# Parts of the softmax shift on GpSimd from the sixth row on, and tile 0's queries split first

## What was changed

From the sixth row of the order on (`POOL_ROWS = 5`), VectorE makes only the row's maximum, into one of two buffers; GpSimd negates it and makes the three parts, and TensorE's `shift_rows` waits for GpSimd. These rows' shift has another slot. At the start, the queries of tile 0 are split ahead of those of tiles 1 to 3 with a semaphore of their own, and 4 instead of 12 filling matmuls follow the keys' transposes.

```diff
--- before.py
+++ after.py
@@ -51,7 +51,7 @@
 ROWS = (0, 1, 2, 3, 4, 6, 8, 10, 12, 14, 15, 13, 11, 9, 7, 5)
 AT = {i: n for n, i in enumerate(ROWS)}
 GROUPS = ((0, 3, 2, 1), (0, 1, 2, 3))
-WARM_START, WARM_PREP, WARM_MAX, WARM_ROWS = 16, (0, 0, 2, 4, 12, 0, 0, 0, 0, 12), 6, 7
+WARM_START, WARM_PREP, WARM_MAX, WARM_ROWS = 16, (0, 0, 2, 4, 12, 0, 0, 0, 0, 4), 6, 7
 SHARE = 1.0
 LEAD = 12
 PREP_STEPS = 10
@@ -62,6 +62,7 @@
 V_TURN = LAG + 1
 LAST_V = 1
 Q_RING = 3
+POOL_ROWS = 5
 
 
 class Uses:
@@ -171,7 +172,9 @@
         lo, s, last = max_window(i)[0], first_slot(i), first_slot(i) + HB * (i + 1) - 1
         q = max(lo - 6, first_slot(ROWS[n - Q_RING + 1]) if n >= Q_RING else 0)
         put("q", (i,), [("A", q)])
-        put("shift", (i,), [("A", s - max(2, 2 * lead(i) // 3))])
+        put("shift", (i,), [("A", s - max(2, lead(i) // 2 + 1 if n >= POOL_ROWS else 2 * lead(i) // 3))])
+        if n >= POOL_ROWS:
+            put("parts", (i,), [("A", max_window(i)[1] - 1)])
         put("finish", (ROWS[n - 1],), [("A", s + 3), ("A", min(s + 5, last)), ("A", min(s + 9, last)), ("A", min(s + 13, last))])
     put("finish", (ROWS[-1],), [("P", 0, 0, e) for e in (0, 1, 3, 5)])
     put("prep", (1,), [("A", n) for n in (0, 1, 3, 5, 6, 8, 9, 10, 11, 13)])
@@ -254,7 +257,7 @@
             return {2: [("xT", STAGE_A, *at)], 3: [("proj", *at, 0)], 4: [("proj", *at, 1)], 9: [("kT", *at)]}.get(step, [])
         if chain == "sim":
             return [("sim",)] if step == 1 else []
-        if chain == "split":
+        if chain in ("split", "parts"):
             return []
         if chain == "gate":
             stage = FFN_STAGE[at[0]]
@@ -415,7 +418,7 @@
         after_q = sb("after_q", [P, PT_RING * GN + 4 * D + GN])
         qT = after_q[:, 0:Q_RING * HJ * HALF].bitcast(BF16).rearrange("p (r n) -> p r n", r=Q_RING)
         m_part = sb("m_part", [P, HJ, HALVES, GT + 1])
-        m = sb("m", [P, H])
+        m = sb("m", [P, 2, H])
         m_rest = sb("m_rest", [P, 2, H])
         probs = sb("probs", [P, P_RING, GN])
         o_sb = sb("o_sb", [P, GN])
@@ -518,10 +521,12 @@
         var_ready, rstd_ready, xn_ready, xnT_ready = (
             sem(n) for n in ("var_ready", "rstd_ready", "xn_ready", "xnT_ready"))
         x_inv_ready = sem("x_inv_ready")
+        row_max, shift_ready = sem("row_max"), sem("shift_ready")
         misc_ready = sem("misc_ready")
         sim_sq_ready, sim_var, sim_pow, sim_ready = (
             sem(n) for n in ("sim_sq_ready", "sim_var", "sim_pow", "sim_ready"))
         gates_exp = sem("gates_exp")
+        q0_ready = sem("q0_ready")
         proj_copied, turned, kparts_ready, kT_ready, qparts_ready, qT_ready = (
             sem(n) for n in ("proj_copied", "turned", "kparts_ready", "kT_ready", "qparts_ready", "qT_ready"))
         mx_ready, mx_free, m_ready = sem("mx_ready"), sem("mx_free"), sem("m_ready")
@@ -727,9 +732,23 @@
                 after(last)
                 pool.tensor_tensor(qp[:, :, :, 2 * PARTS, :], over, qp[:, :, :, PARTS, :], ALU.subtract).then_inc(qparts_ready, 1)
 
+            def shift_parts(i):
+
+                n = AT[i] - POOL_ROWS
+                own, left = m[:, n % 2, :], m_rest[:, 1, :]
+                mp = q_parts[i // GT][:, i % GT, :, QK_ROWS:ST_ROWS]
+                pool.wait_ge(row_max, n + 1)
+                after(pool.tensor_scalar(own, own, -1.0, None, ALU.mult))
+                after(pool.tensor_copy(mp[:, :, 0], own))
+                after(pool.tensor_tensor(left, own, mp[:, :, 0], ALU.subtract))
+                after(pool.tensor_copy(mp[:, :, 1], left))
+                pool.tensor_tensor(mp[:, :, 2], left, mp[:, :, 1], ALU.subtract).then_inc(shift_ready, 1)
+
             for place in places():
                 for chain, at, step in SIDE.get(place, ()):
-                    if chain == "prep" and step == 5:
+                    if chain == "parts":
+                        shift_parts(*at)
+                    elif chain == "prep" and step == 5:
                         pool.wait_ge(turned, at[0] + 1)
                         split_keys(*at)
                         split_queries(*at)
@@ -1030,7 +1049,10 @@
                             for j in range(HJ)], ident_b[:, :])
 
             def q_transposes(i):
-                pe.wait_ge(qparts_ready, i // GT + 1)
+                if i == 0:
+                    pe.wait_ge(q0_ready, 1)
+                else:
+                    pe.wait_ge(qparts_ready, i // GT + 1)
                 turn_q(("qT", i), i)
 
             def max_scores(i, u):
@@ -1062,7 +1084,10 @@
 
             def shift_rows(i):
 
-                pe.wait_ge(m_ready, AT[i] + 1)
+                if AT[i] < POOL_ROWS:
+                    pe.wait_ge(m_ready, AT[i] + 1)
+                else:
+                    pe.wait_ge(shift_ready, AT[i] - POOL_ROWS + 1)
                 turn_q(("shift", i), i)
 
             def scores(i, slot):
@@ -1410,7 +1435,8 @@
                 elif step == 5 and g == 0:
                     dve.wait_ge(turned, 1)
                     split_keys(0)
-                    split_queries(0)
+                    split_queries(0, 1, q0_ready)
+                    split_queries(1, GT, qparts_ready)
 
             def add_bias(g, half):
                 if g == 0 and half == 0:
@@ -1451,18 +1477,20 @@
                 after(dve.tensor_tensor(kp[:, :, 2:PRODUCTS:PARTS, :], wide(over, 2), wide(kp[:, :, 1, :], 2), ALU.subtract))
                 dve.tensor_copy(k_parts[:, :, 1, 0:QK_ROWS], k_parts[:, :, 0, 0:QK_ROWS]).then_inc(kparts_ready, 1)
 
-            def split_queries(g):
-                qp = q_parts[g][:, :, :, 0:QK_ROWS].rearrange("p t h (n d) -> p t h n d", d=HD)
+            def split_queries(first, past, done):
+
+                qp = q_parts[0][:, :, :, 0:QK_ROWS].rearrange("p t h (n d) -> p t h n d", d=HD)
                 q, over = qkv[:, :, 0:D].rearrange("p t (h d) -> p t h d", d=HD), rest[:, :, 0:H, :]
                 wide = lambda src: src.rearrange("p h (o d) -> p h o d", o=1).broadcast_to([P, H, PARTS, HD])
-                for t in range(GT):
+                ts = slice(first, past)
+                for t in range(first, past):
                     last = dve.tensor_copy(qp[:, t, :, 0:PARTS, :], wide(q[:, t, :, :]))
                 after(last)
-                after(dve.tensor_tensor(over, q, qp[:, :, :, 0, :], ALU.subtract))
-                for t in range(GT):
+                after(dve.tensor_tensor(over[:, ts, :, :], q[:, ts, :, :], qp[:, ts, :, 0, :], ALU.subtract))
+                for t in range(first, past):
                     last = dve.tensor_copy(qp[:, t, :, PARTS:2 * PARTS, :], wide(over[:, t, :, :]))
                 after(last)
-                dve.tensor_tensor(qp[:, :, :, 2 * PARTS, :], over, qp[:, :, :, PARTS, :], ALU.subtract).then_inc(qparts_ready, 1)
+                dve.tensor_tensor(qp[:, ts, :, 2 * PARTS, :], over[:, ts, :, :], qp[:, ts, :, PARTS, :], ALU.subtract).then_inc(done, 1)
 
             def max_reduce(i, u):
                 r, j0, nj, k0, nk, piece = max_units(i)[u]
@@ -1474,11 +1502,20 @@
 
             def shift_parts(i):
                 dve.wait_ge(mx_free, MX_BASE[AT[i] + 1])
-                after(dve.tensor_reduce(m[:, :].rearrange("p (j r) -> p j r", r=HALVES),
-                                        m_part[:, :, :, 0:max_pieces(i)], AX_X, ALU.max))
+                n = AT[i] - POOL_ROWS
+                if n > 1:
+                    dve.wait_ge(shift_ready, n - 1)
+                top_of = dve.tensor_reduce(m[:, n % 2, :].rearrange("p (j r) -> p j r", r=HALVES),
+                                           m_part[:, :, :, 0:max_pieces(i)], AX_X, ALU.max)
+                if n >= 0:
+                    top_of.then_inc(row_max, 1)
+                    dve.wait_ge(row_max, n + 1)
+                    return
+                after(top_of)
+                own = m[:, n % 2, :]
                 mp = q_parts[i // GT][:, i % GT, :, QK_ROWS:ST_ROWS]
-                after(dve.tensor_scalar(mp[:, :, 0], m[:, :], -1.0, None, ALU.mult))
-                after(dve.scalar_tensor_tensor(out=m_rest[:, 0, :], in0=m[:, :], scalar=-1.0, in1=mp[:, :, 0],
+                after(dve.tensor_scalar(mp[:, :, 0], own, -1.0, None, ALU.mult))
+                after(dve.scalar_tensor_tensor(out=m_rest[:, 0, :], in0=own, scalar=-1.0, in1=mp[:, :, 0],
                                                op0=ALU.mult, op1=ALU.subtract))
                 after(dve.tensor_copy(mp[:, :, 1], m_rest[:, 0, :]))
                 dve.tensor_tensor(mp[:, :, 2], m_rest[:, 0, :], mp[:, :, 1], ALU.subtract).then_inc(m_ready, 1)
```

## The program it belongs to

```python
def _L0_attn_a_ref(x, Wq, bq, Wk, bk, Wv, bv, Wo, bo):
    ...
    q = (x @ Wq + bq).reshape(B, T, H, D).transpose(0, 2, 1, 3)
    k = x @ Wk + bk
    v = x @ Wv + bv
    q = apply_rope(q)
    k = apply_rope(k)
    att = jnp.einsum('bhqd,bkd->bhqk', q, k) / jnp.sqrt(jnp.float32(D))
    causal = jnp.tril(jnp.ones((T, T), dtype=bool))
    att = jnp.where(causal[None, None], att, jnp.float32(-jnp.inf))
    att = jax.nn.softmax(att, axis=-1)
    out = jnp.einsum('bhqk,bkd->bhqd', att, v)
    out = out.transpose(0, 2, 1, 3).reshape(B, T, C)
    return out @ Wo + bo
...
x = x + _L0_attn_a_ref(_layernorm(x, axis=-1), ...)
```

## Where the time went without the edit

| | before |
|---|---|
| median of 3 runs | 1140.0 us (1139.63 to 1142.82) |
| profiled execution, its own time | 1142.71 us |
| its span | 1140.9 us |
| TensorE (PE) busy | 1036.8 us, 91% |
| VectorE (DVE) busy | 796.3 us, 70% |
| ScalarE (ACT) busy | 620.6 us, 54% |
| GpSimd (POOL) busy | 214.7 us, 19% |
| mean granted clock of TensorE | 0.971 |

### One profiled run, no edit

The page is one execution under the profiler, slowest core; times in us unless marked ns, Lnnn a source line. Parts: engine busy times, 40 slices in busy tenths (PEclk is TensorE's granted clock), DMA queues, the critical chain, the costliest instruction groups (busy, mean ns, idle before and its releaser), DMA issues.

```text
span 1140.9 us, 17556 instructions
## 1 busy us (share of the span) xinstructions
PE 1036.8 (91%) x6064; PEld 592.7 (52%) x6064; DVE 796.3 (70%) x1991; ACT 620.6 (54%) x1274; POOL 214.7 (19%) x326
## 2 busy tenths in 40 slices
PE   7889988888999999988999998989889999999996
PEld 3443332222232233325788865656566687867765
DVE  5677889989988888755766646665467767556543
ACT  1354556656778888884333345564534333266544
POOL 3022133412000000011000024332240110034333
PEclk9597999999999999999999998999999999999999
DMA  4000001000000100002333200001012233100000
GB/s 141 1 2 1 1 2 37 28 13 1 1 1 2 56 2 1 2 1 75 114 128 130 92 1 1 1 1 57 1 56 94 92 113 131 56 1 10 11 10 10
DMA packets 18232, 42.07 MB, mean 37 GB/s; under 512 B 3008, under 2 KB 7664, under 8 KB 18144
## 3 DMA queue, kind: packets, MB, share of 16 engines
q1 hardware_dynamic: 16160, 39.98, 10.5%
q10 hardware_dynamic: 1696, 0.56, 0.2%
q0 software_dynamic: 288, 0.41, 0.2%
HBM read 39.57 MB, written 1.31 MB: 36 GB/s over the span
## 4 chain that ended last, share of the span: by engine, by line
PE 68%; DVE 20%; ACT 6%; issue 3%; POOL 1%; DMA 0%; POOLq 0%; ACTq 0%; DVEq 0%
PE psum L1228 22%; PE psum L1097 10%; DVE m_part L1471 9%; PE psum L1314 7%; PE psum L1078 6%; PE psum L1049 5%; PE psum L1264 4%; PE psum L996 4%; PE psum L1304 3%; ACT probs L798 2%; PE psum L1292 1%; DVE fm L1694 1%; PE psum L1045 1%; DVE xn L1386 1%; ACT v_ones L928 1%
## 5 line engine op out<-in xcount | busy, mean ns | idle before, releaser
L1471 DVE TENSOR_REDUCE m_part<-psum 128x1 f32<-128x384 f32 (+4 forms) x620 | 346.9, 619 | 62.1 <-PE psum L1049 47.1
L798 ACT ACTIVATE probs<-psum 128x512 f32<-128x512 f32 x544 | 293.2, 602 | 143.1 <-PE psum L1078 113.9
L1049 PE MATMUL psum<-kT,after_q 56*128 56x128 bf16 (+3 forms) x832 | 189.7, 320 | 21.3 <-DVE m_part L1471 17.8
L1078 PE MATMUL psum<-after_q,kT 59*128 59x512 bf16 x544 | 170.9, 390 | 9.1 <-ACT probs L798 7.2
L896 ACT ACTIVATE xs_halves<-after_a 128x512 fp32r<-128x512 f32 x128 | 80.9, 633 | 160.3 <-DVE after_a L1591 106.7
L1097 PE MATMUL psum<-probs,v_ones 128*32 128x512 f32 x1088 | 148.9, 621 | 0.0
L1600 DVE TENSOR_TENSOR xs_halves<-after_a,xs_halves 128x512 fp32r<-128x512 f32 x128 | 88.5, 692 | 62.8 <-ACT xs_halves L896 62.8
L1314 PE MATMUL psum<-w_expert_o,aoT 128*128 128x512 f32 x384 | 114.9, 418 | 13.1 <-DVE aoT L1722 6.8
L1228 PE MATMUL psum<-xs_halves,w_expert_q 128*128 128x512 f32 x384 | 114.9, 407 | 9.2 <-ACT xs_halves L896 9.2
L1078 PEld LDWEIGHTS psum<-after_q,kT 59*128 59x128 bf16 x544 | 41.9, 95 | 142.5 <-ACT probs L798 96.9
L1228 PE MATMUL psum<-xs_halves,w_expert_k 128*128 128x512 f32 x384 | 111.6, 399 | 0.0
(11 more groups left out here) (217 smaller groups left out, 1239.7 us busy)
## 6 DMA issues: line engine op xcount, KB each, us to landing
rb<-rw_rows SPq DMA_DIRECT2D x43, 512.0 KB, 3.7
turn<-rw_rows SPq DMA_DIRECT2D x21, 512.0 KB, 3.7
X<-in_L_attn_a_x_dram SPq DMA_DIRECT2D x4, 256.0 KB, 5.4
out_dram<-X SPq DMA_DIRECT2D x4, 256.0 KB, 2.3
rw_rows<-rwT ACTq DMA_DIRECT2D x8, 32.0 KB, 1.6
sq_junk<-in_L_attn_b_W_U_dram POOLq DMA_DIRECT2D x1, 128.0 KB, 3.4
w_v<-in_L_attn_b_W_V_dram POOLq DMA_DIRECT2D x1, 128.0 KB, 6.1
w_qkv<-in_L_attn_a_Wq_dram ACTq DMA_DIRECT2D x1, 64.0 KB, 3.1
```

What stands on the lines that cost most here:

```text
L798: act.activation(probs[:, n % P_RING, :], st_bank(n), ACT.Exp, scale=SCALE_A).then_inc(probs_ready, 1)
L1049: last = pe.matmul(mx_bank(n)[:, w * a:w * a + w], qT[lo:lo + QK_ROWS, AT[i] % Q_RING, P * (j0 + a):P * (j0 + a) + P], kT[lo:lo + QK_ROWS, ...
L1078: last = pe.matmul(st_bank(n), kT[lo:lo + ST_ROWS, P * j:P * j + P], qT[lo:lo + ST_ROWS, AT[i] % Q_RING, w * x:w * x + w], start=True, sto ...
L1471: dve.tensor_reduce(m_part[:, j0:j0 + nj, r, piece], mx_bank(n)[:, 0:nj * nk * P].rearrange("p (a b) -> p a b", a=nj), AX_X, ALU.max).then ...
```

## On the chip

The kernel now needs 1.2% less time.

| | before | after |
|---|---|---|
| median | 1139.87 us (4 runs) | 1126.45 us (4 runs, 1124.24 to 1130.05) |
| ratio after / before | | 0.9881, 95% interval 0.9858 to 0.9904 |
| profiled execution, its own time | 1142.71 us | 1124.24 us |
| its span, mean granted clock | 1140.9 us, 0.971 | 1122.4 us, 0.978 |

A forecast was written before the change was run, and what follows sets the result against it. The prediction took VectorE to set the first stage's pace wherever TensorE is not itself full. It summed 2.5 us at the start and 4 us of VectorE's time to 6.5 us less, predicting 1133.7 us, range 1130 to 1138.5.

The forecast's parts named there:

- VectorE's freed time: From the sixth row on: 0.94 us a row dropped, 10.3 us for eleven rows, of which an estimated 40%, 4 us, shows.
- The new slots: The shift's other slots from the sixth row on: the forecast's sum has no term for them.
- TensorE's clock: No term in the sum; named only as a risk, falling earlier with less filling, time then about 1144 us.
- The start: Row 0: transposes near 16.3 us instead of 18.87, maxima 2.5 us earlier, all on the path.
- chain of five operations: GpSimd's small operations: about 1.2 us with semaphores, hidden in six slots, some 5 us, before TensorE wants the result.
- The forecast's way to the other side: Clock falls earlier, or rows wait for GpSimd behind a long split: about 1144 us; chance of slower 0.06.

## Afterwards

### Why the kernel became 13 us faster and not 6

**The main cause is VectorE's freed time.** From the sixth row on, GpSimd makes the three parts of the shift, and VectorE is rid of four short operations a row. With only this part of the change, the start being that of before, the kernel took 1129.4 us against 1140.6, 11.2 us less; with four operations of the same shapes put back on VectorE, and everything else left on GpSimd, it took 1137.1 against 1139.5 in its own set of runs. So some 8 of the 11 us go with the time that VectorE no longer spends. That GpSimd makes the parts gives nothing as such: with the operations put back the kernel took as long as the kernel before with only the shift moved to its new slot, 1137.0 us.

**The forecast's weighting of that time was too low, and this is the first step that failed.** It counted four operations with their waits, 0.94 us a row and 10.3 us in all, which is right, and let 40% of them show, 4 us, because TensorE has work of its own behind many slots. The first stage runs in 544 slots, one for each exponential of ScalarE over 512 columns, and 16 rows share them; a row's stretch goes from its first exponential to the next row's. Compared stretch by stretch at equal clock, with and without the operations put back, ten stretches, those of the sixth to the fifteenth row, differ by 5.0 us. The fifth row's stretch, in which the first of the new chains lies, adds 0.8 us against the kernel before. That makes 5.8 us, 56% of the 10.3; the medians say 8 us, with the clock in them.

**What the time was worth went with TensorE's waits, not with VectorE's busy share.** In the stretches of rows 5 to 10 the kernel before had TensorE wait for VectorE's reductions for 0.9, 3.1, 2.2, 6.4, 3.8 and 1.7 us, and the freed 0.94 us was worth 0.8, 0.92, 0.52, 0.85, 0.54 and 0.73 us. In rows 11 to 15 TensorE waited for 0.5 us or less in each, and it was worth 0.3, 0.3, 0.4, 0.45 and nothing. VectorE was busy for 87% of the eighth row (38.6 of 44.5 us) and for 87% of the eleventh too. The eleventh with the operations put back, then without: of some 0.94 us a third shows.

```profile
332.62:375.37 42.75, 39.83 (x312) 11.68 (x311) 37.60 (x76) 35.69 (x69) 1.75 (x6) 1.00 0.04 16
```

```profile
324.16:366.59 42.43, 39.71 (x312) 11.68 (x311) 36.84 (x72) 35.69 (x69) 1.73 (x6) 1.00 0.06 16
```

A row of this view has the stretch, its length, the busy time of TensorE, of its weight loads, of VectorE, ScalarE and GpSimd, each with its number of instructions, TensorE's mean clock, and two numbers of the DMA. The share should have been read for each stretch, from TensorE's waits there, and not set once.

**The new slots were priced at nothing, without a reason, and this is the second step that failed: they gave 2.5 us.** With nothing but the shift moved to its new slot the kernel took 1137.0 us against 1139.5, with an interval from 0.7 to 7.0 us less. In the profiles, at equal clock, the gain lies in rows 8 to 12: 0.6, 0.3, 0.45, 0.45 and 0.80 us. TensorE's transposes and ScalarE's copy of 1.03 us meet other neighbours there; which of those meetings costs less was not separated. The sixth and seventh rows became 2.6 us shorter besides, with 3.4 us less at the lower clock level: all three profiled kernels with the old slots have a fall of the clock in these rows, none of the five with the new slots has.

**A third term, TensorE's clock, stood in no sum.** It was named only as the way to a slower time. In the profiled executions, from slot 40 to the end of the first stage, TensorE was at its lower level (1.2 and not 2.4 GHz) for 10.2 us before, 3.4 us with the GpSimd part alone and for none after the change. What that is worth is seen where the instructions are the same: in slots 124 to 168, the eighth row, the kernel before took 44.45 us at a mean clock of 0.92, and with only the start changed 46.33 us at 0.85, VectorE being as busy in both. The kernel after took 39.47 us there at 1.00. Before, the start alone, after:

```profile
203.42:247.87 44.45, 37.58 (x244) 12.03 (x242) 38.63 (x101) 26.61 (x51) 17.66 (x22) 0.92 0.08 25
```

```profile
198.64:244.97 46.33, 39.96 (x244) 12.53 (x242) 38.60 (x100) 26.70 (x50) 17.66 (x22) 0.85 0.09 24
```

```profile
190.69:230.16 39.47, 34.49 (x244) 11.35 (x242) 36.63 (x95) 26.17 (x50) 17.06 (x26) 1.00 0.14 37
```

1.88 us more for 6.8 us more at the lower level is about 0.3 us for each. By this the 6.8 us that the GpSimd part had less of make 2 us. The price isn't the same everywhere: in slots 0 to 12 the same instructions took 4.7 us more for 10.2 us more, 0.46 us for each. Ahead of the first fall in the eighth row of the kernel before (221.2 us), TensorE had been busy for 13.42 of 16 us and waited for VectorE for 2.3 us, 1.3 of them in one wait just before. The start changed alone and the whole change have the same instructions up to slot 40, and spent 27.3 and 20.5 us there at the lower level. The page "TensorE: Matmul & The Clock Gate" of the Trainium skill says, in the part on the clock gate, of the slow matmuls at a kernel's start that their number is "run-variable" for one and the same kernel; these two traces agree as far as the early clock goes. So the 18.5 us between the two profiled executions are partly luck; the medians' 13.4 are the better number.

**All runs brought to an equal clock give the same order of terms.** Every run lists its span and mean granted clock, and with the lower level at half of the full clock that gives its time at the lower level. Over the 19 runs of the kernel before, a straight line gives 0.30 us of time for each microsecond at the lower level, and over all 90 runs, with one price for all kernels, 0.35. At equal clock by that line, which is an estimate, the start alone is 2.9 us faster than the kernel before (give or take 0.7), the new slots alone 4.0 (0.7), the GpSimd part alone 8.5 (1.0), the same with the operations put back 3.1 (0.7), and the whole change 12.3 (0.9). So VectorE's freed time is about 5 us at equal clock, as in the profiles, the slots are worth more than their median says, and the rest of the 8 us comes with the clock. The 12 runs of the three kernels with VectorE relieved have a mean clock of 0.977, the 58 of the kernel before, of the slots alone and of the operations put back 0.975: about 6 us less at the lower level, worth some 2 us. The margin of those 6 us is 4, so that relief raises the clock is likely, and its size isn't settled.

**The start was forecast rightly in the trace, and is blurred in the medians.** The forecast had the first transposes near 16.3 us and the first maximum 2.5 us earlier; they came at 16.46 us and 2.41 us earlier. The start alone took 1140.7 us against 1140.6, with an interval from 4.3 us faster to 1.0 slower, at a mean clock of 0.972 over its ten runs against 0.974; at equal clock it is the 2.9 us above. On top of the GpSimd part it is the 2.9 us between 1129.4 and 1126.5, in two sets of runs whose intervals overlap. With only the fewer filling matmuls the kernel took 1141.4 us, with an interval that holds no change at all; in its profiled execution TensorE idled for 2.47 us, and its clock fell at 19.0 us.

**GpSimd stays hidden, though dearer than forecast.** The forecast had 1.2 us for its chain of five operations with their semaphores, from a row of 128x4, and some 5 us before TensorE wants the result. On 128x16 the operations take 0.23 to 0.27 us each and the chain 1.56 us; the parts are there 1.87 us after the maximum began, against 1.18 on VectorE. TensorE took them up 2.9 to 5.5 us after the maximum began, no sooner than 1.0 us after they were there in any row, so none of it reached the time. VectorE too takes about 0.20 us for 128x16, and 0.35 us for a cast of 128x384 with 24 times the elements. The page "VectorE: DVE Perf Modes" of the Trainium skill, in its section on the errata of SBUF-source operations, says that such operations pay a fixed extra latency each; these rows agree. As 24 times the elements take only 0.15 us more, nearly all of the 0.20 us is there whatever the size, and that made the chain worth moving.

The forecast's way to the other side did not come in the changed kernel: no row waited for GpSimd, and its mean clock over four runs was 0.976. Without the GpSimd part it may have: the 20 runs with only the start or only the filling matmuls changed had a mean clock of 0.972, the 38 of the kernel before 0.975. The sum had the share of VectorE's time too small and missed two terms of the same sign, the slots and the clock.

### What to carry to other kernels

Short operations with a wait behind each can cost a busy engine their full length plus the wait; move such a chain to an idle engine when its result isn't wanted before it can be done there (here it was there after 1.9 us and wanted after 2.9 us or more). Price the freed time stretch by stretch, by how long the engine behind waits for it: where TensorE waited for VectorE for 0.9 us a row or more, half to nearly all of the freed 0.94 us showed, elsewhere half or less, partly at the same busy share of VectorE. Price a moved slot too. To prove such a cause, put equal work without use back on the relieved engine: the gain must go. And list each run's clock beside its time: here it hid a gain of the size of the start's.

### What the runs showed of the hardware

- TensorE's clock goes with one kernel's spread: 1136.3 to 1147.1 us over 19 runs of the kernel before, with 0.3 us for each microsecond at the lower level. The same instructions ahead of slot 12 ran in 32.5 us in one execution and in 37.2 us in another.
- On 128x16 GpSimd is little slower than VectorE for one operation: a cast to bf16 took 0.253 us against 0.205, a subtraction into bf16 0.27 against 0.23.
